# One of sixteen dx·B products moves from VectorE to GpSimd, and the carry copies from GpSimd to ScalarE

### What is the reference?

```python
A_bar = jnp.exp(dt_e * A)
Bu = dt_e * B_coef[:, :, None, :] * xc[..., None]
def step(h, inp):
    Ab, bu, c = inp
    h = Ab * h + bu
    y = jnp.einsum('bds,bs->bd', h, c)
    return (h, y)
```

### What was edited?

For unit 10 (`PUS = (10,)`) PE spreads no B and DVE forms no products. SP stores row 10 of the coefficients in DRAM, loads it back spread over 128 partitions (`b_one`), and POOL multiplies both halves of dx by it, straight into unit 10's place in the ring of h, behind its own prod of unit 6. ACT writes unit 10's two decays into PSUM (the B bank and `bu_ps`, which hold no B and no product for this unit), behind those of unit 11. The scan of unit 10 reads the decay from PSUM and the product from h, in place. The carry copies of even chunks go from POOL to ACT, ahead of the decays that reuse the place. Semaphore counts follow.

```diff
+PUS = (10,)
...
+        b_one = sb("b_one", [128, T])
+        b_row = nc.dram_tensor("b_row", (2, len(PUS), T), F32, kind="Internal").ap()
...
+        def wait_decay(eng, n, u, k):
+
+            turn = u + 1 if u in PUS else u - 1 if u - 1 in PUS else u
+            eng.wait_ge(s["decay_ready"], (n * NS + turn) * HALVES + k)
+
+        def wait_carry(eng, n, u):
+
+            before = n * NS + u - RING
+            if before >= 0:
+                k, w = divmod(before, NS)
+                eng.wait_ge(s["carry_kept"], (k + 1) // 2 * NS + (w + 1 if k % 2 == 0 else 0))
...
             # PLAN, pool: unit 6
-                [],
+                ["pool_bu0"],
...
             # PLAN, sync: unit 4
-                ["c2_out"],
+                ["c2_out", "b_load0"],
...
             # sync, c_store
+                for k, u in enumerate(PUS):
+                    sp_.dma_start(b_row[par, k:k + 1], coef[u:u + 1, :]).then_inc(s["b_stored"], 16)
+
+            def b_load(k):
+                def piece_(n, par):
+                    sp_.wait_ge(s["b_stored"], 16 * len(PUS) * (n + 1))
+                    wait(sp_, "pool_bu", n, k)
+                    sp_.dma_start(b_one[:, :], b_row[par, k:k + 1].broadcast_to([128, T])).then_inc(s["b_loaded"], 16)
+                return piece_
...
+            def pool_bu(k):
+                u = PUS[k]
+
+                def piece_(n, par):
+                    pool.wait_ge(s["b_loaded"], 16 * (len(PUS) * n + k + 1))
+                    wait(pool, "a_dx", n)
+                    wait_unit(pool, "prod_ready", n, u - RING)
+                    wait_carry(pool, n, u)
+                    nc.gpsimd.tensor_tensor(h[:, u % RING, :, :], dx[:, par, :, :],
+                                            b_one[:, :].unsqueeze(1).broadcast_to([128, HALVES, T]), ALU.mult)\
+                        .then_inc(s["pool_bu"], 1)
+                return piece_
...
             # pool, unit
-                last = nc.gpsimd.tensor_tensor(prod[:, u % RING, :, :], h[:, u % RING, :, :], cbc, ALU.mult)
-                if par == 0:
-                    last = nc.gpsimd.tensor_copy(carry[:, u, :], h[:, u % RING, :, T - 1])
-                last.then_inc(s["prod_ready"], 1)
+                nc.gpsimd.tensor_tensor(prod[:, u % RING, :, :], h[:, u % RING, :, :], cbc, ALU.mult)\
+                    .then_inc(s["prod_ready"], 1)
...
+            def keep_carry(n, u):
+
+                wait_unit(act, "scanned", n, u, HALVES)
+                nc.scalar.activation(carry[:, u, :], h[:, u % RING, :, T - 1], ACT.Copy).then_inc(s["carry_kept"], 1)
...
             # act, decays
+                    if u in PUS:
+                        wait_unit(act, "scanned", n, u - (B_BANKS, 1)[i], HALVES, (HALVES, 1)[i])
+                        dst = (b_ps[u % B_BANKS], bu_ps)[i][:, :]
+                    else:
+                        dst = decay[:, place, i, :]
+                    nc.scalar.activation(dst, dt[:, par, i, :], ACT.Exp, scale=nega[:, i, u:u + 1])\
+                        .then_inc(s["decay_ready"], 1)
 
             def unit(n, u, in_b):
+                k, w = n + (u + AHEAD - RING) // NS, (u + AHEAD - RING) % NS
+                if 0 <= k < CHUNKS and k % 2 == 0:
+                    keep_carry(k, w)
                 m, v = n + (u + AHEAD) // NS, (u + AHEAD) % NS
-                if 0 <= m < CHUNKS:
+                if 0 <= m < CHUNKS and v not in PUS:
                     decays(m, m % 2, v)
+                if 0 <= m < CHUNKS and v - 1 in PUS:
+                    decays(m, m % 2, v - 1)
...
             # vector, unit
                 for i in range(HALVES):
+                    if u in PUS:
+                        break
...
+                    if u in PUS:
+                        wait(dve, "pool_bu", n, PUS.index(u) + 1)
+                    else:
+                        wait_bu(dve, n, u, i + 1)
+                    wait_decay(dve, n, u, i + 1)
                     if i == 0:
                         wait_unit(dve, "prod_ready", n, u - RING)
+                        wait_carry(dve, n, u)
                     start = 0.0 if par == 0 else carry[:, u, i:i + 1]
...
+                    place = h[:, u % RING, i, :]
+                    kept, added = ((b, bu_ps)[i][:, :], place) if u in PUS else (decay[:, u % RING, i, :], bu[i][:, :])
+                    nc.vector.tensor_tensor_scan(place, kept, added, start, ALU.mult, ALU.add).then_inc(s["scanned"], 1)
```

More of the change, by code:

```diff
@@ L177, in build @@
             a_stats a_mv a_rstd a_xr a_tr a_xT a_zx a_zxc a_silu a_zs a_wx a_coef a_hi a_rem1 a_mid a_S a_ld a_dt a_dx diag_ready
-            b_ready bu_ready decay_ready c_stored c_loaded0 c_loaded1 c_loaded2 c_loaded3 scanned prod_ready y_added y_skip yg_ready
+            b_ready bu_ready decay_ready c_stored b_stored pool_bu b_loaded c_loaded0 c_loaded1 c_loaded2 c_loaded3 scanned carry_kept prod_ready y_added y_skip yg_ready
             c1_xs c1_wout c1_stats c1_mv c1_rs c1_n c1_x1 c1_xstats c1_xmv c1_xrs c1_xf c1_tr c1_xfT
@@ L188, in build @@
         PER = dict(a_rstd=3, a_zx=2 * HALVES, a_zxc=HALVES, a_zs=HALVES, a_dt=HALVES, a_dx=HALVES,
-                   b_ready=NS, bu_ready=NS * HALVES, decay_ready=NS * HALVES,
+                   pool_bu=len(PUS), b_ready=NS - len(PUS), bu_ready=(NS - len(PUS)) * HALVES, decay_ready=NS * HALVES,
                    scanned=NS * HALVES, prod_ready=NS, y_added=NS,
@@ L206, in wait_unit, with spread_before, wait_b, wait_bu @@
                 eng.wait_ge(s[name], value)
+        def spread_before(u):
+            return u - sum(v < u for v in PUS)
+        def wait_b(eng, n, u):
+            eng.wait_ge(s["b_ready"], n * (NS - len(PUS)) + spread_before(u) + 1)
+        def wait_bu(eng, n, u, k):
+            eng.wait_ge(s["bu_ready"], (n * (NS - len(PUS)) + spread_before(u)) * HALVES + k)
+        def wait_decay(eng, n, u, k):
[6 more added lines that the diff above has]
+                eng.wait_ge(s["carry_kept"], (k + 1) // 2 * NS + (w + 1 if k % 2 == 0 else 0))
         def twait(eng, name, count):
@@ L325, in build @@
                     "c2_zstats@4", "", "", ""],
[L326 to L329, removed]
[4 rows of a table added]
         }
@@ L385, in stage_of @@
                 return "a0"
-            if name in ("c_load3", "c_load4", "c_load5", "c_load6", "c_load7", "skip"):
+            if name in ("c_load3", "c_load4", "c_load5", "c_load6", "c_load7", "skip") or name[:6] in ("b_load", "pool_b"):
                 return "b"
@@ L531, in _ @@
             pieces = {f"c_load{k}": c_load(k) for k in range(NS // CU)}
+            pieces.update({f"b_load{k}": b_load(k) for k in range(len(PUS))})
             def t_store(j):
@@ L653, in unit @@
                 cbc = csb[:, group % C_RING, u % CU, :].unsqueeze(1).broadcast_to([128, HALVES, T])
-                last = nc.gpsimd.tensor_tensor(prod[:, u % RING, :, :], h[:, u % RING, :, :], cbc, ALU.mult)
-                if par == 0:
-                    last = nc.gpsimd.tensor_copy(carry[:, u, :], h[:, u % RING, :, T - 1])
-                last.then_inc(s["prod_ready"], 1)
-            pieces = {"a_rstd": a_rstd, "rem1": rem1_, "S": S_, "dx": dx_,
+                nc.gpsimd.tensor_tensor(prod[:, u % RING, :, :], h[:, u % RING, :, :], cbc, ALU.mult)\
+                    .then_inc(s["prod_ready"], 1)
+            pieces = {"a_rstd": a_rstd, **{f"pool_bu{k}": pool_bu(k) for k in range(len(PUS))}, "rem1": rem1_, "S": S_, "dx": dx_,
                       "c1_rs": root("c1_mv", "c1_rs", "c1_n", 1), "c1_x1": c1_x1, "c1_xrs": root("c1_xmv", "c1_xrs", "c1_xf", 2),
@@ L775, in coef_ @@
                     act.wait_ge(s["c_stored"], 16 * n)
+                    act.wait_ge(s["b_stored"], 16 * len(PUS) * n)
                 wait(act, "a_rem1", n - 1)
@@ L843, in masks @@
                 return piece_
+            def keep_carry(n, u):
+                wait_unit(act, "scanned", n, u, HALVES)
+                nc.scalar.activation(carry[:, u, :], h[:, u % RING, :, T - 1], ACT.Copy).then_inc(s["carry_kept"], 1)
             def decays(n, par, u):
                 place = u % RING
-                wait_unit(act, "scanned", n, u - RING, HALVES)
+                if u not in PUS:
+                    wait_unit(act, "scanned", n, u - RING, HALVES)
                 if n == 0 and u == 0:
@@ L853, in decays @@
                         wait(act, "a_dt", n, i + 1)
-                    nc.scalar.activation(decay[:, place, i, :], dt[:, par, i, :], ACT.Exp,
-                                         scale=nega[:, i, u:u + 1]).then_inc(s["decay_ready"], 1)
+                    if u in PUS:
[5 more added lines that the diff above has]
+                        .then_inc(s["decay_ready"], 1)
             def unit(n, u, in_b):
+                k, w = n + (u + AHEAD - RING) // NS, (u + AHEAD - RING) % NS
+                if 0 <= k < CHUNKS and k % 2 == 0:
+                    keep_carry(k, w)
                 m, v = n + (u + AHEAD) // NS, (u + AHEAD) % NS
```

(21 more changed lines are left out.)

### What does the profiler show before the change?

One profiled execution on the slowest core, in us unless ns is written; L12 is line 12 of the kernel. 1 busy time (PEld: TensorE's weight loads), 2 busy tenths in 40 slices (PEclk: granted clock), 3 DMA queues, 4 the chain that ended last, 5 costly groups with the idle time before them and its releaser, 6 DMA issues.

```text
span 577.4 us, 6481 instructions
## 1 busy us (share of the span) xinstructions
PE 498.6 (86%) x1555; PEld 240.2 (42%) x1555; DVE 546.2 (95%) x1004; ACT 375.4 (65%) x663; POOL 470.0 (81%) x446
## 2 busy tenths in 40 slices
PE   4889679867887999889997999989997999888892
PEld 3334224323343445354443545354444544344661
DVE  6599999999999999989999999999999999999686
ACT  2977763778458655947677846957676756561573
POOL 6187886798689968799898999899898997978543
PEclk9989999999999999979999999989997999799997
DMA  4251231123212322122221131212222222100001
GB/s 98 56 188 53 99 119 70 42 75 110 74 73 75 105 78 67 43 73 76 74 92 56 59 111 49 84 67 91 74 91 75 64 97 68 65 1 0 20 18 38
DMA packets 27589, 41.43 MB, mean 72 GB/s; under 512 B 5718, under 2 KB 19232, under 8 KB 27552
## 3 DMA queue, kind: packets, MB, share of 16 engines
q1 hardware_dynamic: 26752, 40.75, 21.5%
q10 hardware_dynamic: 800, 0.27, 0.2%
HBM read 38.65 MB, written 2.36 MB: 71 GB/s over the span
## 4 chain that ended last, share of the span: by engine, by line
PE 38%; DVE 20%; issue 17%; ACT 14%; POOL 8%; DMA 1%; DVEq 0%; ACTq 0%; POOLq 0%
PE y_ps L1470 14%; DVE h L1120 11%; PE w_ps L1337 7%; ACT decay L854 5%; DVE bu_ps L1112 4%; POOL prod L654 3%; PE w_ps L1402 2%; PE w_ps L1423 2%; PE w_ps L1451 2%; PE b_ps L1461 2%; POOL hm L641 2%; PE y_ps L1395 1%; DVE st L1026 1%; ACT L854 1%; PE w_ps L1379 1%
## 5 line engine op out<-in xcount | busy, mean ns | idle before, releaser
L654 POOL TENSOR_TENSOR prod<-h,csb 128x1024 f32<-128x1024 f32 x128 | 301.6, 2358 | 45.0 <-issue 29.3
L1470 PE MATMUL y_ps<-prod,ident 128*128 128x512 f32 x512 | 248.4, 611 | 2.1 <-DVE yg L1057 1.1
L854 ACT ACTIVATE decay<-dt,nega 128x512 f32<-128x512 f32 x256 | 168.1, 715 | 9.1 <-DVE h L1120 8.8
L1470 PEld LDWEIGHTS y_ps<-prod,ident 128*128 128x128 f32 x512 | 100.6, 197 | 90.2 <-issue 82.5
L1112 DVE TENSOR_TENSOR bu_ps<-b_ps,dx 128x512 f32<-128x512 f32 x128 | 86.5, 676 | 2.7 <-PE b_ps L1461 2.1
L1112 DVE TENSOR_TENSOR b_ps<-b_ps,dx 128x512 f32<-128x512 f32 x128 | 88.0, 688 | 0.3 <-POOL dx L598 0.3
L1120 DVE TENSOR_TENSOR_SCAN h<-decay,carry,bu_ps 128x512 f32<-128x512 f32 x64 | 81.3, 1271 | 0.0
L1120 DVE TENSOR_TENSOR_SCAN h<-decay,carry,b_ps 128x512 f32<-128x512 f32 x64 | 80.3, 1254 | 0.0
L1120 DVE TENSOR_TENSOR_SCAN h<-decay,bu_ps 128x512 f32<-128x512 f32 x64 | 77.4, 1210 | 0.1
L1461 PE MATMUL b_ps<-S,sel 99*128 99x512 bf16 x126 | 50.1, 398 | 30.6 <-DVE h L1120 29.0
L1120 DVE TENSOR_TENSOR_SCAN h<-decay,b_ps 128x512 f32<-128x512 f32 x64 | 76.4, 1194 | 0.0
(11 more groups left out here) (222 smaller groups left out, 672.2 us busy)
## 6 DMA issues: line engine op xcount, KB each, us to landing
csb<-c_rows SPq DMA_DIRECT2D x64, 512.0 KB, 3.6
xa<-in_L_attn_x_dram SPq DMA_DIRECT2D x8, 256.0 KB, 5.0
xres<-in_L_attn_x_dram SPq DMA_DIRECT2D x8, 256.0 KB, 4.7
out_dram<-ob SPq DMA_DIRECT2D x6, 256.0 KB, 2.5
out_dram<-ob SPq DMA_DIRECT2D x4, 128.0 KB, 1.8
win_n<-in_L_attn_W_in_dram ACTq DMA_DIRECT2D x1, 256.0 KB, 4.2
c_rows<-coef SPq DMA_DIRECT2D x8, 32.0 KB, 1.6
w<-in_L_ffn_W_dram SPq DMA_DIRECT2D x3, 48.0 KB
```

Source lines behind the costliest of these rows:

```text
L654: last = nc.gpsimd.tensor_tensor(prod[:, u % RING, :, :], h[:, u % RING, :, :], cbc, ALU.mult)
L854: nc.scalar.activation(decay[:, place, i, :], dt[:, par, i, :], ACT.Exp, scale=nega[:, i, u:u + 1]).then_inc(s["decay_ready"], 1)
L1470: last = nc.tensor.matmul(y_ps[i][:, :], ident[:, :], prod[:, u % RING, i, :], start=(u == 0), stop=(u == NS - 1))
```

### How fast was the old version?

| | |
|---|---|
| time, median of 3 runs | 580.1 us (577.86 to 581.06) |
| the profiled execution: its own time | 579.15 us |
| the profiled execution: its span | 577.4 us |
| mean granted TensorE clock | 0.965 |
| DVE busy | 546.2 us (95%) |
| PE busy | 498.6 us (86%) |
| POOL busy | 470.0 us (81%) |
| ACT busy | 375.4 us (65%) |

### Faster or slower?

The edit cost 2.2% of the run time.

The changed kernel takes 593.33 us (median of 4 runs, 590.52 to 594.72) where the kernel before took 579.08 us in the same comparison: a ratio of 1.0224, 95% interval 1.0178 to 1.0269. It is slower by 2.2%; faster by 1.3% had been forecast. The profiled execution took 592.3 us, its span is 590.6 us.

What follows compares the result with a forecast made beforehand. The prediction took VectorE (DVE) to bound the kernel where the change acts: 580.1 us, less 9.4 for the products leaving DVE, plus 1.8 lost to POOL's delay of dx and semaphore waits, gives 572.5 us, range 568.5 to 578.0.

Steps and rivals of the forecast that it cites:

- DVE sets the pace, and a pair of products is worth 1.18 us: Unit 10 on DVE, busy 64.69 of 65 us: two products leave its stream per chunk, 9.4 us over 8 chunks.
- POOL can take the added product in its waits for ACT: POOL gains 18.9 us of products, hands off 11.8 us of copies, and takes part in waits, about 2.7 us per chunk.
- the two waits that were named: POOL's waits for ACT in the kernel before: 10.3 us before x1 and 11.2 us before rem1.
- The 64 copies on ACT wait for the same scans as the decays behind them, so nothing of them comes onto the path: ACT, busy 65% of the span, gains 64 short carry copies; nothing was expected from them on the path.
- the term that was put at nothing: The 64 carry copies moved to ACT, expected to add nothing on the path.
- The new decay leaves DVE about one scan of slack: Unit 10's decay on ACT waits for scans of units 8 and 9, leaving DVE about one scan of slack.
- POOL's delay reaches dx in the odd chunks, 1.8 us: Odd chunks: late dx delays the next chunk's first product; with semaphore waits 1.5 to 2 us lost, 1.8 in the sum.
- The way to the other side: POOL absorbs nothing, 589.6 us: DVE waits for each added POOL product through dx or prod: plus 18.9 us, about 589.6 us; chance of slower 0.07.
- the forecast gain of 7.6 us: Whole kernel: from 580.1 us to the predicted 572.5 us, 9.4 us saved on DVE less 1.8 us lost.
- the term of 9.4 us: DVE's saving from unit 10's missing products: 8 pairs at 1.18 us each.

### Why was the prediction wrong?

The main cause of the slowdown is one wait. The new product on POOL is written into a place of h that is free only when ACT has copied that place's last column, and in even chunks this copy stands late in ACT's stream: POOL idled 19.5 us for it in four chunks, x1 behind it (the sum of the norm and the residual, on POOL) came late, and DVE idled 12.2 us for x1 in three of them (while the first chunk is scanned there is no x1 yet). With the product written into another place that is free by the scan alone, all else as in the change, the kernel took 576.4 us instead of 593.3; with that one copy moved forward in ACT's stream it took 578.7.

- **DVE sets the pace, and a pair of products is worth 1.18 us.** The size of the work was right. With the product in the other place and ACT computing unit 10's decays ahead of unit 11's, the step from the scan of unit 9 to that of unit 10 shrinks over chunks 1 to 7 from 32.6 to 24.5 us, 1.16 us a chunk (table below). But most of it does not leave the time: that kernel took 576.6 us, 3.0 us less than before (2.2 to 4.8 by the interval).
- **POOL can take the added product in its waits for ACT.** Right, and more than was claimed: with the product in the other place and cut to 8 of 512 columns, the rest left out, the kernel was not faster (577.6 against 576.4 us). Only one of the two waits that were named gives room. With the cut product POOL waits 11.7 us for ACT before x1, with the whole one 1.7 us; before rem1 (the first remainder of the coefficients) it is 11.1 and 11.4 us; the other 6.2 us came out of POOL's waits before its prods (47.6 and 41.4 us).
- **The 64 copies on ACT wait for the same scans as the decays behind them, so nothing of them comes onto the path.** This is the step that failed: the term that was put at nothing cost 16.9 us (593.3 against 576.4 us with the product in the other place). It is true for ACT, where the copies alone left the time at 578.7 us; but the step asked only what a copy waits for, not who waits for the copy. Before, the product's place would have been freed by POOL itself, since the copy stood right behind prod in POOL's own stream. Moving the copy put another engine's program order between two instructions of POOL. With the copies back on POOL and the product kept, the kernel took 579.2 us.
- **The new decay leaves DVE about one scan of slack.** It did not: the scan of unit 10 waited for its decay 1.8 us in three chunks of the changed kernel, and 4.4 us in five with the product in the other place. With the product in the other place, in chunk 4, ACT began this decay 4.8 us after the end of the scan of unit 8 that frees its bank, and had computed the two of unit 11 first; with the order swapped these waits are gone.
- **POOL's delay reaches dx in the odd chunks, 1.8 us.** Not seen: DVE has no wait for dx behind the first chunk, and the odd chunks came out 1.4 us shorter in all. The delay went to x1, and in the even chunks.
- **The way to the other side: POOL absorbs nothing, 589.6 us.** The time did end on that side, and beyond it, by another way; POOL absorbs its product.

Where the forecast gain of 7.6 us went once the wait is away can be read from the starts of the first scan of each unit. The steps between neighbours, summed over chunks 1 to 7, in us:

| step between scans | before | changed kernel | product in the other place | the same, ACT computes unit 10's decays first |
|---|---|---|---|---|
| unit 9 to 10 | 32.6 | 38.7 | 28.1 | 24.5 |
| unit 10 to 11 | 24.4 | 25.8 | 25.9 | 25.8 |
| unit 11 to 15 | 112.0 | 116.4 | 113.1 | 114.4 |

With the product in the other place, 4.6 of about 8 us are gained at unit 10, because ACT is late with its decay; 1.5 us are paid back at unit 11, whose first product overwrites the bank that held unit 10's second decay and so waits for the scan just in front of it; 1.1 us more between units 11 and 15. With the decays first the 8.1 us are there; 1.4 return at unit 11 and 2.4 between units 11 and 15, where DVE waits for PE, and PE for POOL's hm, the masked hidden values of the feed-forward block. Each column is one execution, and the last row is 110.6 us in the kernel with the copies on ACT alone, whose products are those of before, so 1 to 1.5 us in that row can be scatter. With the decays first chunks 1 to 7 together are 4.8 us shorter than before, and 1.6 us of this are lost behind the last chunk, where TensorE's granted clock was 0.50 (1.2 of 2.4 GHz) for 3.4 us and DVE waited 5.4 us for PE instead of 3.8. So the term of 9.4 us was mis-sized as well, with 3.0 us measured: DVE was busy for 64.69 of 65 us in one stretch before, and yet the next waits, 0.4 to 2.0 us at a time, were reached by a gain of 1.2 us a chunk. What would be gained with PE's wait for hm taken away was not tried.

ACT's copy did start behind everything ahead of it in the stream although its scan had ended 8.7 us before. The Trainium skill, "PSUM — Partial Sum Buffer", § Engine vs sequencer instructions, says that the queues of ScalarE, VectorE and GpSimd are strictly first in, first out; the trace agrees.

### What carries over to other kernels?

When work moves to another engine, ask of its destination: who frees this place, and where does that instruction stand in its engine's stream? Two moves that cost nothing alone (579.2 us with the product on POOL alone, 578.7 us with the copies on ACT alone, 579.6 to 579.7 us before in the same comparisons) can cost 2% together, when one of them waits for the other; a place that is freed by an event already on the path (here the scan) avoids it. And the work taken from an engine at 99% is worth only the distance to the next waits (here 3.0 of 9.4 us): look at what that engine would wait for if it came a microsecond earlier.

### What did the runs show of the hardware?

The scan of 128x512 takes the same time with its decay in PSUM and its addend in SBUF, in place, as the other way round: 1.19 and 1.20 us in an even chunk, where the groups of before have 1.21 and 1.19. Unit 11's first product, which waits on a semaphore for the scan just in front of it, starts 0.10 us after that scan's end (317.62 + 1.20 in chunk 4 of the changed kernel, then 318.92), where a product without such a wait starts 0.09 us before it (302.49 + 1.20, then 303.60, in the same chunk). The difference of 0.19 us is the 0.2 us per chunk of the step from unit 10 to 11; no run tested it by itself. The Trainium skill, "VectorE: DVE Perf Modes", § The DRAIN you can't avoid, says of a row of eight copies that a semaphore after each costs nothing extra. This pair, a product that waits for a scan, differs: 0.19 us in the trace.

The product of two halves took 2.36 us on POOL where DVE took 0.68 + 0.69 us and, since they overlap, 1.18 us of its stream. The Trainium skill, "GPSIMD Engine Reference", § 4.1 Engine selection, puts two-input elementwise work on GpSimd at about twice VectorE's time; the trace has 1.7 times by durations and 2.0 by starts. A copy of 128x2 took 197 ns on ACT and 185 ns on POOL.
